# Two more state buffers, one ring buffer fewer, and a new placement of the lower products in a graph-plus-scan kernel on one core

## The chip, the core and the metric

The kernel runs on one core of one Trainium2 chip. The core has five engines that run their own instruction lists and meet only at semaphores: PE (TensorE, matrix products; its weight loads are shown as PEld), DVE (VectorE), ACT (ScalarE), POOL (GpSimd) and SP (SyncE, which here only issues DMA transfers). The metric is the device time of one execution in microseconds (us). The profile is of one execution, whose engines' own span is a little shorter than its device time.

## The reference, cut to what matters

Two graph layers over the same dense 8192 x 8192 matrix `adj`, whose nonzero pattern is symmetric but whose values are not; `x` is 8192 x 128. The second layer ends in a selective scan over the 8192 rows with 256 channels and 16 states for each channel.

```python
h = max(layernorm(x), 0)
D = adj.sum(axis=1); d = (D + 1e-9) ** -0.5
x = x + relu((adj * d[:, None] * d[None, :]) @ h @ W.T + b)          # layer 0
h = max(layernorm(x), 0)
h = layernorm(relu(adj @ h @ gcn_w + gcn_b)) * ln_g + ln_b           # layer 1
xz = h @ w_in; xc, z = xz[:, :256], xz[:, 256:]
u = silu(causal 4-tap convolution of xc + conv_b)
dbc = u @ w_xp                                    # 8 ranks, 16 of B, 16 of C
dt = softplus(dbc[:, :8] @ w_dt + b_dt)
for t in range(8192):                             # state: 256 channels x 16
    hst = exp(dt[t][:, None] * -exp(A_log)) * hst + dt[t][:, None] * B[t] * u[t][:, None]
    ys[t] = hst @ C[t]
x = x + ((ys + u * D_skip) * silu(z)) @ w_out
```

## The kernel before, in words

Nodes lie in 8 strips of 1024 rows. `adj` is laid out on the host in blocks of 256 source nodes by 1024 rows, 1 MB each, two 128-source pieces of 1024 columns. All loads of blocks go through a ring of buffers, `ring`, on SP's queue, in the order of the list `loads` (lines 110 to 119), each waiting for the last user of its buffer.

Three passes follow each other. **Pass A** reads the whole matrix: DVE adds all blocks of a strip for the degrees, PE takes the products of layer 0 whose sources are already scaled. **Pass B** reads the upper blocks from the last strip back; each piece is split by ACT (`high_part`, L1126 and L1129) and DVE (`low_part`, L669 and L674) into a high and a low part, and PE (`split_product`, L914) takes the products of both layers, twelve matmuls for a piece. For each strip DVE finishes layer 0 (`complete`), POOL makes the scale factors (`norm_scale`), and ACT writes the normalised input of layer 1 (`layer1_input`, L1072) between two pieces, after piece number 7 of that strip (L1173). **Pass C** reads the lower blocks for layer 1 and holds the scan; the change is nearly all here.

Pass C works on 16 chunks of 512 rows. Time is counted in slots: slot `g = 16 k + n` scans state `n` of chunk `k`. Before slot 0 there are lead slots from -24 on without scans, and after slot 255 a tail. In every slot, in each engine's own list:

- PE broadcasts one row of B to all partitions for the next slot (`L975`, the step named b below), sums finished states into `y_ps` with an identity matrix (`L984`, four states that were added up before; in the last three chunks `L995`, pairs), then runs the chunk's small products (`gcn` L1004, transpose L1021, the four steps `xz0` to `xz3` L1032 and L1036, `dbc` L1044, `dt` L1054, `out` L1013), and at last some products of the lower blocks (`c_products`, L954). A unit of these is one matmul of 128 sources by 512 rows; a load is four units.
- DVE multiplies b by `dt * u` (L752) and runs two scans of 512 elements (L819), 128 channels each, into a state buffer `hs[g % HSB]`; beside it bias, statistics, split, skip, residual (L762 to L802) and, at a chunk's handover, the sum of its lower products (L736 to L743).
- ACT copies the last column of the scans (L1193), makes the exponentials two slots ahead (L1201), and evacuates PE's small products.
- POOL multiplies the state buffer by C (L531). Four states that belong together (a quad) are summed thus: for the first three quads of a chunk, after the product of state 3, 7 or 11 POOL issues a DMA that adds two buffers onto the two before them (L541, 1 MB, accumulating), and after the product of state 6, 10 or 14 it waits for that DMA and adds the remaining two (L537). The last quad is added by POOL alone (L546, L550). POOL also does the products `dt * u` (L519) and the gate (L524).

Which small product stands in which slot is set by the stage constants of lines 70 to 74: a stage with the number s of chunk k stands in slot 16 k + s. PE sums quad n of a chunk in slot 4 n + `QSUM[n]` of that chunk, so 9, 13, 17 and 19, and DVE may reuse a state buffer `HSB` slots after its scan, if PE has summed it (first buffer of a quad) or POOL has added it (the others; L810 to L816). The units are dealt out by the loop of lines 169 to 180: evenly, as many as the rest of the units over the rest of the slots, so two or three in each. The state buffers lie in pairs, three pairs in the arena and two in the ring buffers that pass C doesn't use.

SP's list in pass C holds, for every second slot, a load of two rows of C, broadcast (L461), which waits for POOL's products up to slot g - 1 (L459), and behind it the block loads whose buffer was last used up to that slot.

## Time and profile before

| | us |
|---|---|
| median of 3 runs (lowest, highest) | 2566.11 (2565.34, 2566.75) |
| profiled execution, device time | 2564.81 |
| its span, first to last instruction | 2563.0 |
| pass C with its lead, from the first L954 to the end | 1399 to 2563 |
| first product for a scan (slot 0) | 1458.2 |
| chunks 2 to 12 | 1592 to 2340 |
| chunks 13 to 15, to the end of the last scan | 2340 to 2545 |

Busy shares of the whole span mix three passes, so the sections below read stretches. An instruction's row gives its start and duration in us, the engine, the line, what it writes and reads, and in square brackets how long the engine sat idle before it and which instruction ended that. In the views of waits a row is one pair of a waiting line and the line that ended the wait, with the sum, the count and the longest.

### The profile page before, as it was taken

The page shows a single profiled execution, that of the slowest core. Times are in us where ns is not written, and L with a number is a line of the kernel's source. Part 1 is how long each engine was busy: PE and PEld are TensorE (multiplying, and loading weights), DVE is VectorE, ACT ScalarE, POOL GpSimd, SP SyncE. Part 2 cuts the span into 40 slices and gives each one's busy share as a digit, 9 for nine tenths or more (in the row PEclk, how much of TensorE's full clock was granted, in tenths as well). Part 3 has the DMA queues.
Part 4 walks back from the last instruction along what each step waited for, and adds up shares of the span by engine and source line. Part 5 has one row for each costly group of instructions (what it writes and reads, how often), then busy time and mean ns, then how long its engine had stood idle before and what let it go on. Part 6 is the DMA issues. An engine that isn't in the chain of part 4 may idle for free.

```text
span 2563.0 us, 21769 instructions
## 1 busy us (share of the span) xinstructions
PE 2206.2 (86%) x6736; PEld 1245.0 (49%) x6736; DVE 1995.6 (78%) x1999; ACT 971.5 (38%) x1696; POOL 1031.7 (40%) x550
## 2 busy tenths in 40 slices
PE   0337788999999999999999889899998899989866
PEld 0112334444447777878787334444444444444333
DVE  7899998897545666565655389989988899889886
ACT  0000000000014555455544455555555555555552
POOL 1101110111000000000000288888988899889665
PEclk9968899999999999999999999999999999999898
DMA  9999999999757555565554688988888888886221
GB/s 392 408 414 421 421 416 388 398 400 356 260 232 250 208 208 204 194 213 192 189 195 165 232 260 278 277 264 276 275 274 263 258 279 277 269 257 215 71 75 41
DMA packets 133090, 683.36 MB, mean 267 GB/s; under 512 B 14928, under 2 KB 15728, under 8 KB 80880
## 3 DMA queue, kind: packets, MB, share of 16 engines
q1 hardware_dynamic: 110592, 604.02, 63.0%
q0 software_dynamic: 5616, 40.90, 7.9%
q10 hardware_dynamic: 16768, 37.05, 3.9%
q8 instruction: 56, 0.92, 0.1%
q14 instruction: 58, 0.48, 0.1%
HBM read 624.76 MB, written 16.25 MB: 250 GB/s over the span
## 4 chain that ended last, share of the span: by engine, by line
PE 47%; POOL 23%; DMA 11%; issue 10%; DVE 7%; ACT 2%; POOLq 0%; ACTq 0%; SPq 0%; DVEq 0%
PE ps L914 19%; PE ps L833 14%; POOL arena L531 9%; DMA ring<-adj 6%; PE ps L954 6%; POOL ring L531 6%; DVE arena L655 4%; DMA arena<-adj 4%; PE ps L1032 3%; PE ps L984 2%; POOL arena L537 2%; POOL ring L537 1%; POOL arena L519 1%; POOL rstd L490 1%; POOL arena L546 1%
## 5 line engine op out<-in xcount | busy, mean ns | idle before, releaser
L914 PE MATMUL ps<-adj_parts,h_parts 128*128 128x512 f32 x2592 | 599.7, 393 | 11.7 <-ACT adj_parts L1129 11.4
L914 PEld LDWEIGHTS ps<-adj_parts,h_parts 128*128 128x128 f32 x2592 | 489.3, 189 | 119.5 <-ACT adj_parts L1129 13.9
L954 PE MATMUL ps<-ring,diag_h 128*128 128x512 f32 x1152 | 538.1, 599 | 0.0
L655 DVE TENSOR_TENSOR arena<-arena,ring 128x2048 f32<-128x2048 f32 x180 | 412.3, 2291 | 60.1 <-DMA ring<-adj 49.7
L833 PE MATMUL ps<-ring,arena 128*128 128x512 f32 x824 | 379.6, 619 | 56.0 <-DMA ring<-adj 56.0
L531 POOL TENSOR_TENSOR arena<-arena 128x1024 f32<-128x1024 f32 x156 | 373.6, 2401 | 90.9 <-ACT state L1193 90.4
L819 DVE TENSOR_TENSOR_SCAN arena<-arena,state,ps 128x512 f32<-128x512 f32 x312 | 381.8, 1265 | 26.9 <-PE ps L984 16.9
L674 DVE TENSOR_TENSOR adj_parts<-ring,adj_parts 128x1024 fp32r<-128x1024 f32 x216 | 264.2, 1225 | 97.9 <-ACT adj_parts L1129 87.0
L1201 ACT ACTIVATE arena<-arena,a_sb 128x512 f32<-128x512 f32 x512 | 338.5, 709 | 0.5
L752 DVE TENSOR_TENSOR ps<-arena,ps 128x1024 f32<-128x1024 f32 x256 | 309.8, 1210 | 37.0 <-PE ps L975 37.0
L954 PEld LDWEIGHTS ps<-ring,diag_h 128*128 128x128 f32 x1152 | 219.9, 194 | 240.2 <-issue 236.0
L486 POOL TENSOR_SCALAR nmr<-mv 128x8 f32<-128x8 f32 (+1 forms) x32 | 23.9, 746 | 757.4 <-DVE mv L580 756.1
L833 PEld LDWEIGHTS ps<-ring,arena 128*128 128x128 f32 x824 | 162.0, 199 | 266.2 <-issue 266.2
L1129 ACT ACTIVATE adj_parts<-ring 128x1024 fp32r<-128x1024 f32 x216 | 226.7, 1052 | 113.8 <-PE ps L914 111.8
L819 DVE TENSOR_TENSOR_SCAN ring<-arena,state,ps 128x512 f32<-128x512 f32 x200 | 244.8, 1265 | 16.9 <-PE ps L984 11.0
L531 POOL TENSOR_TENSOR ring<-ring,arena 128x1024 f32<-128x1024 f32 x100 | 239.3, 2401 | 45.8 <-ACT state L1193 45.3
L975 PE MATMUL ps<-parts,pick 96*128 96x512 f32 x256 | 172.4, 674 | 92.9 <-DVE arena L819 58.1
L500 POOL TENSOR_TENSOR rstd<-base,minus_half 128x8 f32<-128x8 f32 x8 | 13.1, 1636 | 550.6 <-DVE base L606 550.6
L1072 ACT ACTIVATE arena<-arena,nmr,rstd 128x128 f32<-128x128 f32 x128 | 51.9, 481 | 457.0 <-POOL nmr L493 457.0
L669 DVE TENSOR_TENSOR h_parts<-arena,h_parts 128x256 fp32r<-128x256 f32 x108 | 45.7, 423 | 136.5 <-ACT h_parts L1126 136.1
L975 PEld LDWEIGHTS ps<-parts,pick 96*128 96x128 f32 x256 | 48.7, 190 | 197.3 <-issue 192.7
L855 PE MATMUL ps<-ones,arena 128*128 128x1 f32 x128 | 23.4, 312 | 122.9 <-DVE arena L657 122.9
(108 smaller groups left out, 2215.4 us busy)
## 6 DMA issues: line engine op xcount, KB each, us to landing
ring<-adj SPq DMA_DIRECT2D x452, 1024.0 KB, 9.2
arena<-c_scratch SPq DMA_DIRECT2D x128, 512.0 KB, 5.1
diag_h<-adj SPq DMA_DIRECT2D x32, 1024.0 KB, 12.6
arena<-adj SPq DMA_DIRECT2D x28, 1024.0 KB, 16.6
arena<-arena POOLq DMA_DIRECT2D x16, 1024.0 KB, 11.8
arena<-x ACTq DMA_DIRECT2D x16, 512.0 KB, 7.6
arena<-ring POOLq DMA_DIRECT2D x8, 1024.0 KB, 12.3
ring<-ring POOLq DMA_DIRECT2D x8, 1024.0 KB, 11.5
```

What stands on the lines that cost most here:

```text
L531: nc.gpsimd.tensor_tensor(buf, buf, c_row, ALU.mult).then_inc(mult_done, 1)
L537: nc.gpsimd.tensor_tensor(first, first, second, ALU.add).then_inc(quad_done, 1)
L655: nc.vector.tensor_tensor(acc, acc, v, ALU.add).then_inc(adds_done, 1)
L674: nc.vector.tensor_tensor(halves(adj_parts[:, buf, 1, :]), piece_of(slot_block(slot_of[q]), a), halves(adj_parts[:, buf, 0, :].bitcast(F32 ...
L752: nc.vector.tensor_tensor(dbu_ps[g % 2], w[k % 2], b_ps[g % 2].unsqueeze(1).to_broadcast([P, HALVES, T]), ALU.mult)\
L819: nc.vector.tensor_tensor_scan(hs[g % HSB][:, h, :], da[g % 3][:, h, :], dbu_ps[g % 2][:, h, :], state[:, h, n:n + 1], ALU.mult, ALU.add). ...
L833: last = nc.tensor.matmul(acc[:, c, :], tile_of(h, JT * s + a), blk[:, (c * JT + a) * MM:(c * JT + a + 1) * MM], start=start and a == 0, s ...
L914: last = nc.tensor.matmul(acc[:, c, :], h_parts[:, blk % 2, layer, h_part, a * F:(a + 1) * F], adj_parts[:, buf, adj_part, c * MM:(c + 1) ...
L954: last = nc.tensor.matmul(acc_c[k % 2] if k >= 2 else y_ps[:, k, :], tile_of(h1, PJ * p + j), blk[:, j * T:(j + 1) * T], start=first and j ...
L975: nc.tensor.matmul(b_ps[(g + 1) % 2], pick[:, nn:nn + 1].to_broadcast([KP, P]), pv[0:KP, :], start=True, stop=True).then_inc(b_ready, 1)
L1129: nc.scalar.activation(halves(adj_parts[:, buf, 0, :]), piece_of(slot_block(slot_of[q]), a), ACT.Copy).then_inc(hi_ready, 1)
L1201: last = nc.scalar.activation(da[(g + 2) % 3][:, h, :], dt[k % 2][:, h, :], ACT.Exp, scale=a_sb[:, h, n:n + 1])
```

## The change

The state buffers grow from ten to twelve (`HSB`), and the ring of pass C shrinks from five block buffers to four (`RING_C`); the freed ring buffer becomes the sixth pair of state buffers. PE's sums of quads stand later: in slots 11, 15, 18 and 20 of the chunk instead of 9, 13, 17 and 19. Skip, gate, residual and store stand one slot later. The stages from `gcn` to normalising and transposing stand one to two slots earlier, and the four `xz` steps stand in slots -13, -11, -9 and -8 instead of -12 to -9. In the lead, four units fewer stand ahead of the first `gcn`; chunk 0's SiLU of u follows its `xz1` at once; its product `dt * u` is taken by DVE in place of POOL. The split of DVE stands behind the scans of its slot instead of before them. A handover is taken three slots after the last unit instead of two. In pass B, ACT's `layer1_input` stands after piece 9 instead of 7 for all strips but the first of them.

The units of pass C are no longer dealt out evenly: `small_us(g)` adds up fixed costs of the small products of a slot, and each slot gets units in proportion to `SLOT_US` less that sum.

```diff
-RING_C = 5
+RING_C = 4
-HSB = 10
+HSB = 12
-GCN, BIAS, STATS, AGGREGATE, NORMALISE = -24, -23, -22, -18, -17
-TRANSPOSE, XZ, SILU, DBC, SPLIT = -13, -12, -8, -7, -6
+GCN, BIAS, STATS, AGGREGATE, NORMALISE = -26, -25, -23, -19, -18
+TRANSPOSE, XZ, SILU, DBC, SPLIT = -14, (-13, -11, -9, -8), -8, -7, -6
-QSUM, NSUM = (9, 9, 9, 7), 6
-LOAD_X1, SKIP, GATE, OUT, RESIDUAL, STORE = 22, 20, 21, 30, 31, 32
+QSUM, NSUM = (11, 11, 10, 8), 6
+LOAD_X1, SKIP, GATE, OUT, RESIDUAL, STORE = 22, 21, 22, 30, 32, 33
+SLOT_US = 4.2
...
-    products[FIRST_SLOT - 1] = units[2][:ahead] + units[3][:ahead] + units[0]
+    products[FIRST_SLOT - 1] = units[2][:ahead] + units[3][:PJ] + units[0]
...
+    def small_us(g):
+        us = 0.25
+        for stage, cost in ((GCN, 1.2), (TRANSPOSE, 0.5), (XZ[0], 3.7), (XZ[1], 3.7), (XZ[2], 1.1), (XZ[3], 1.1),
+                            (DBC, 2.0), (DT, 0.3), (DT + 1, 0.3), (OUT, 2.3)):
+            us += cost if chunk_at(g, stage) is not None else 0
+        return us + 1.75 * sum(chunk_at(g, DS // QUADS * n + QSUM[n]) is not None for n in range(QUADS))
...
-        due += (len(rest) - n - due) / (end - g) if g > DBC else n < len(units[1])
+        if g > DBC:
+            room = sum(max(SLOT_US - small_us(h), 0) for h in range(g, end))
+            due += (len(rest) - n - due) * max(SLOT_US - small_us(g), 0) / room
+        else:
+            due += n < len(units[1])
...
-                handover[k] = g + 2
+                handover[k] = g + 3
...
                 k = chunk_at(g, WEIGHTED_U)
-                if k is not None:
+                if k:
...
+                if chunk_at(g, WEIGHTED_U) == 0:
+                    dve.wait_ge(dt_ready, 1)
+                    nc.vector.tensor_tensor(w[0], dt[0], u[0], ALU.mult).then_inc(w_ready, 1)
...
-                    if m == 7:
+                    if m == (7 if n == 1 else 9):
                         layer1_input(n)
...
+                        if (c, k) == (1, 0):
+                            silu_u(0)
```

On PE, in slots 1 to 5 of the third chunk, the order before was this (a row of L975 begins a slot, L984 is a quad's sum, L1021 the transpose, L1032 an `xz` step of four taps, L954 the units):

```order
L975 MATMUL ps<-parts,pick 128x512
L984 MATMUL ps<-arena,ident 128x512 x2
L954 MATMUL ps<-ring,diag_h 128x512 x2
L975 MATMUL ps<-parts,pick 128x512
L954 MATMUL ps<-ring,diag_h 128x512 x2
L975 MATMUL ps<-parts,pick 128x512
L984 MATMUL ps<-ring,ident 128x512 x2
L1021 MATMUL ps<-ident,arena 128x128 x4
L954 MATMUL ps<-ring,diag_h 128x512 x3
L975 MATMUL ps<-parts,pick 128x512
L1032 MATMUL ps<-arena,w_conv 128x512 x4
L954 MATMUL ps<-ring,diag_h 128x512 x2
```

and with the change, where the same steps have the lines L990, L999, L1036, L1047 and L969, for slots 1 to 4:

```order
L990 MATMUL ps<-parts,pick 128x512
L969 MATMUL ps<-ring,diag_h 128x512 x4
L990 MATMUL ps<-parts,pick 128x512
L999 MATMUL ps<-arena,ident 128x512 x2
L1036 MATMUL ps<-ident,arena 128x128 x4
L969 MATMUL ps<-ring,diag_h 128x512 x2
L990 MATMUL ps<-parts,pick 128x512
L1047 MATMUL ps<-arena,w_conv 128x512 x4
L990 MATMUL ps<-parts,pick 128x512
L999 MATMUL ps<-arena,ident 128x512 x2
L969 MATMUL ps<-ring,diag_h 128x512 x2
L990 MATMUL ps<-parts,pick 128x512
```

The two `xz` steps no longer stand in neighbouring slots and have no units beside them; the sum of the third quad and the transpose moved to slot 2, and slot 1 has four units.

On PE, slots 10 to 13 of the same chunk, before (L1054 is a `dt` step):

```order
L975 MATMUL ps<-parts,pick 128x512
L954 MATMUL ps<-ring,diag_h 128x512 x2
L975 MATMUL ps<-parts,pick 128x512
L1054 MATMUL ps<-parts,wdt_parts 128x512
L954 MATMUL ps<-ring,diag_h 128x512 x3
L975 MATMUL ps<-parts,pick 128x512
L1054 MATMUL ps<-parts,wdt_parts 128x512
L954 MATMUL ps<-ring,diag_h 128x512 x2
L975 MATMUL ps<-parts,pick 128x512
L984 MATMUL ps<-ring,ident 128x512 x2
L954 MATMUL ps<-ring,diag_h 128x512 x3
```

and with the change (L1069 is the `dt` step):

```order
L990 MATMUL ps<-parts,pick 128x512
L969 MATMUL ps<-ring,diag_h 128x512 x3
L990 MATMUL ps<-parts,pick 128x512
L999 MATMUL ps<-ring,ident 128x512 x2
L1069 MATMUL ps<-parts,wdt_parts 128x512
L969 MATMUL ps<-ring,diag_h 128x512 x2
L990 MATMUL ps<-parts,pick 128x512
L1069 MATMUL ps<-parts,wdt_parts 128x512
L969 MATMUL ps<-ring,diag_h 128x512 x4
L990 MATMUL ps<-parts,pick 128x512
L969 MATMUL ps<-ring,diag_h 128x512 x4
```

The units of these four slots grew from ten to thirteen, and the quad sum moved from slot 13 to slot 11.

On PE, in the lead, from `dbc` of chunk 0 to the first b, before:

```order
L1044 MATMUL ps<-arena,wx_sb 104x512 x2
L954 MATMUL ps<-ring,diag_h 128x512 x2
L1054 MATMUL ps<-parts,wdt_parts 128x512
L954 MATMUL ps<-ring,diag_h 128x512 x2
L1054 MATMUL ps<-parts,wdt_parts 128x512
L954 MATMUL ps<-ring,diag_h 128x512 x8
L975 MATMUL ps<-parts,pick 128x512
```

and with the change:

```order
L1059 MATMUL ps<-arena,wx_sb 104x512 x2
L969 MATMUL ps<-ring,diag_h 128x512 x3
L1069 MATMUL ps<-parts,wdt_parts 128x512
L969 MATMUL ps<-ring,diag_h 128x512 x4
L1069 MATMUL ps<-parts,wdt_parts 128x512
L969 MATMUL ps<-ring,diag_h 128x512 x11
L990 MATMUL ps<-parts,pick 128x512
```

Between `dbc` and the first b there are now 18 units instead of 12. POOL's list keeps its order around the accumulating transfers: three products between the issue and the add at states 7 to 10, three products and the gate at states 3 to 6.

## Rows read from the trace of the kernel before

**Rows 1.** The page's first line, and what the engines did in all.
```profile
span 2563.0 us, 21769 instructions
PE 2206.2 (86%) x6736; PEld 1245.0 (49%) x6736; DVE 1995.6 (78%) x1999; ACT 971.5 (38%) x1696; POOL 1031.7 (40%) x550
```

**Rows 2.** Busy time by stretch: chunks 2 to 12, then 13 to 15.
```profile
core 0: us, PE busy (x) PEld busy (x) DVE busy (x) ACT busy (x) POOL busy (x), PEclk, DMA share, GB/s
1592.00:2340.00 748.00, 678.12 (x1812) 322.11 (x1812) 677.28 (x682) 419.12 (x770) 664.59 (x339) 0.96 0.87 272
2340.00:2545.10 205.10, 157.40 (x383) 72.15 (x384) 180.68 (x166) 95.82 (x183) 136.64 (x66) 0.90 0.22 74
```

**Rows 3.** Waits of DVE in chunks 2 to 12: total us, times, longest.
```profile
DVE ps L752 <- PE ps L975: 27.6, 27, 2.4
DVE arena L819 <- PE ps L984: 16.9, 6, 4.2
DVE ring L819 <- PE ps L984: 6.6, 4, 2.9
```

**Rows 4.** Waits of POOL in chunks 2 to 12.
```profile
POOL arena L531 <- ACT state L1193: 28.2, 22, 3.0
POOL ring L531 <- ACT state L1193: 18.6, 15, 3.0
POOL arena L537 <- DMA arena<-arena: 8.2, 6, 2.5
POOL ring L537 <- DMA ring<-ring: 7.0, 3, 3.0
...
POOL arena L537 <- DMA arena<-ring: 2.5, 2, 1.7
POOL ring L537 <- DMA ring<-arena: 2.5, 2, 1.8
```

**Rows 5.** The 33 accumulating transfers of line L541, chunks 2 to 12.
```profile
DMA to landing us min/median/max: 9.3/11.9/14.0
```

**Rows 6.** POOL in time order, one transfer after state 7, and its add.
```profile
1768.19 0.87 POOL L541 DMA_DIRECT2D ring<-arena  x1 [0.30 <-POOL arena L531]
1768.80 2.65 POOL L531 TENSOR_TENSOR arena<-arena 128x1024 f32<-128x1024 f32 x1
1773.71 4.74 POOL L531 TENSOR_TENSOR arena<-arena 128x1024 f32<-128x1024 f32 x2 [2.26 <-ACT state L1193]
1780.24 2.36 POOL L537 TENSOR_TENSOR ring<-ring 128x1024 f32<-128x1024 f32 x1 [1.79 <-DMA ring<-arena]
```

**Rows 7.** Waits of DVE in chunks 13 to 15, up to 2541 us.
```profile
DVE arena L796 <- PE ps L995: 7.6, 2, 4.7
DVE arena L743 <- PE ps L954: 3.1, 1, 3.1
DVE ps L752 <- PE ps L975: 2.8, 2, 1.6
DVE arena L802 <- PE ps L1013: 2.1, 2, 1.0
```

**Rows 8.** PE and DVE in time order at the end.
```profile
2541.83 10.46 PE L995 MATMUL ps<-arena,ident 128*128 128x512 f32 x24
2542.03 0.69 DVE L802 TENSOR_TENSOR arena<-ps,arena 128x512 f32<-128x512 f32 x1 [4.06 <-PE ps L1013]
```

**Rows 9.** ACT and PE in time order in pass B, one strip.
```profile
915.64 0.49 ACT L1072 ACTIVATE diag_h<-arena,nmr,rstd 128x128 f32<-128x128 f32 x1 [1.43 <-POOL nmr L493]
...
920.45 14.80 PE L914 MATMUL ps<-adj_parts,h_parts 128*128 128x512 f32 x56 [1.90 <-ACT adj_parts L1129]
```

**Rows 10.** Waits of PE in pass B, from 777 to 1400 us.
```profile
PE ps L914 <- ACT adj_parts L1129: 11.4, 6, 1.9
```

**Rows 11.** PE and DVE in time order at the end of the lead.
```profile
1450.84 7.03 PE L954 MATMUL ps<-ring,diag_h 128*128 128x512 f32 x16
1457.31 0.79 PE L975 MATMUL ps<-parts,pick 96*128 96x512 f32 x1
...
1458.21 1.23 DVE L752 TENSOR_TENSOR ps<-arena,ps 128x1024 f32<-128x1024 f32 x1 [3.04 <-PE ps L975]
```

**Rows 12.** The 108 block loads of L431 in chunks 2 to 12.
```profile
DMA to landing us min/median/max: 5.3/8.7/14.0
```

More of the change, by code:

```diff
@@ L115, in build @@
         pairs_of[k] = pairs_of[k][BPS // 2:] + pairs_of[k][:BPS // 2]
-    loads += [("C", k, p) for k in (2, 3) for p in pairs_of[k][:BPS // 2]]
+    loads += [("C", k, p) for k, n in ((2, BPS // 2), (3, 1)) for p in pairs_of[k][:n]]
     loads += [("C", k, p) for k in (0, 1) for p in pairs_of[k]]
-    loads += [("C", k, p) for k in (2, 3) for p in pairs_of[k][BPS // 2:]]
+    loads += [("C", k, p) for k, n in ((2, BPS // 2), (3, 1)) for p in pairs_of[k][n:]]
     loads += [("C", k, p) for k in range(4, NCH) for p in pairs_of[k]]
@@ L161, in build @@
     ahead = BPS // 2 * PJ
-    products[FIRST_SLOT - 1] = units[2][:ahead] + units[3][:ahead] + units[0]
-    rest = units[1] + units[2][ahead:] + units[3][ahead:] + [unit for k in range(4, NCH) for unit in units[k]]
+    products[FIRST_SLOT - 1] = units[2][:ahead] + units[3][:PJ] + units[0]
+    rest = units[1] + units[2][ahead:] + units[3][PJ:] + [unit for k in range(4, NCH) for unit in units[k]]
+    QUADS = DS // 4
+    def small_us(g):
[4 more added lines that the diff above has]
+        return us + 1.75 * sum(chunk_at(g, DS // QUADS * n + QSUM[n]) is not None for n in range(QUADS))
     handover = {0: FIRST_SLOT}
-    end = DS * (NCH - 1) + GCN - 1
+    end = DS * (NCH - 1) + GCN - 2
     n, due = 0, 0.0
     for g in range(FIRST_SLOT, end):
-        due += (len(rest) - n - due) / (end - g) if g > DBC else n < len(units[1])
+        if g > DBC:
[3 more added lines that the diff above has]
+            due += n < len(units[1])
         while due >= 1 - 1e-6 and n < len(rest):
@@ L173, in build @@
             last = (p, j) == (pairs_of[k][-1], PJ - 1)
-            if k > 3 and g < handover.get(k - 2, end) or last and g + 2 < DS * (k - S1B) + GCN + 6:
+            if k > 3 and g < handover.get(k - 2, end) or last and g + 3 < DS * (k - S1B) + GCN + 6:
                 break
@@ L186, in build @@
     for g in range(FIRST_SLOT, LAST_SLOT):
-        for stage, kinds in ((GCN, ["gcn"]), (OUT, ["out"]), (TRANSPOSE, ["tr"]), (XZ, ["xz0"]), (XZ + 1, ["xz1"]),
-                             (XZ + 2, ["xz2"]), (XZ + 3, ["xz3"]), (DBC, ["dbc"]), (DT, ["dt0"]),
+        for stage, kinds in ((GCN, ["gcn"]), (OUT, ["out"]), (TRANSPOSE, ["tr"]), (XZ[0], ["xz0"]), (XZ[1], ["xz1"]),
+                             (XZ[2], ["xz2"]), (XZ[3], ["xz3"]), (DBC, ["dbc"]), (DT, ["dt0"]),
                              (DT + 1, ["dt1"])):
@@ L778, in _ @@
                     aggregate(CT)
-                k = chunk_at(g, SPLIT)
-                if k is not None:
-                    dve.wait_ge(bc_high, k + 1)
-                    low = parts[k % 2][LOW:KD, :]
-                    nc.vector.tensor_tensor(low, misc_of("dbc", k)[LOW:KD, :], low.bitcast(F32), ALU.subtract)\
-                        .then_inc(misc_free, 1)
                 for h in range(HALVES):
@@ L820, in _ @@
                                                      state[:, h, n:n + 1], ALU.mult, ALU.add).then_inc(scan_done, 1)
+                k = chunk_at(g, SPLIT)
+                if k is not None:
+                    dve.wait_ge(bc_high, k + 1)
+                    low = parts[k % 2][LOW:KD, :]
+                    nc.vector.tensor_tensor(low, misc_of("dbc", k)[LOW:KD, :], low.bitcast(F32), ALU.subtract)\
+                        .then_inc(misc_free, 1)
+                if chunk_at(g, WEIGHTED_U) == 0:
+                    dve.wait_ge(dt_ready, 1)
+                    nc.vector.tensor_tensor(w[0], dt[0], u[0], ALU.mult).then_inc(w_ready, 1)
         @block.tensor
@@ L1186, in evacuate, with silu_u @@
                     .then_inc(misc_free, 1)
+            def silu_u(k):
+                evacuated(act, "xz1", k)
+                nc.scalar.activation(u[k % 2], cv, ACT.Silu).then_inc(u_ready, 1)
             for g in range(FIRST_SLOT, LAST_SLOT):
@@ L1234, in _ @@
                 for c in range(2 * HALVES):
-                    k = chunk_at(g, XZ + c)
+                    k = chunk_at(g, XZ[c])
                     if k is None:
@@ L1246, in _ @@
                 if k is not None:
-                    evacuated(act, "xz1", k)
-                    nc.scalar.activation(u[k % 2], cv, ACT.Silu).then_inc(u_ready, 1)
+                    if k:
+                        silu_u(k)
                     evacuated(act, "xz3", k)
```

5 lines of the change are left out of this document (2 added, 3 removed).

## The prediction

> **What bounds the kernel now.** I read the page's first part, then busy time by stretch, then the waits of DVE and of POOL inside one stretch, then single instructions of POOL in time order. The page alone names PE, busy for 86% of the span [rows 1]; that is a mean over three passes, and nearly the whole change lies in pass C, so the stretch decides. In chunks 2 to 12, eleven chunks in 748.00 us or 68.0 us for a chunk, PE is busy for 678.12, DVE for 677.28 and POOL for 664.59 us [rows 2]: 61.6, 61.6 and 60.4 us for a chunk. Three engines at nine tenths, none full: what is lost, some 6 us for a chunk, is lost in how they wait for each other, and the question is which waits are cause and which only follow.
>
> DVE's waits show the two places that the change is aimed at. Its product L752 waited 27.6 us for b, and its scans 16.9 + 6.6 us for the sum of a quad [rows 3]. The first comes from PE's full slots (two `xz` steps in neighbouring slots with units beside them), the second from the third quad's sum, for which PE waits for POOL. Together they are 51.1 us, 4.6 for a chunk.
>
> POOL's waits say whether that can be had. It waited 28.2 + 18.6 = 46.8 us for the state copy that follows a scan, and 8.2 + 7.0 + 2.5 + 2.5 = 20.2 us for its own accumulating transfers [rows 4]: 4.3 and 1.8 us for a chunk, 6.1 in all. Without them its list takes 68.0 - 6.1 = 61.9 us. The first sort looks as if a faster DVE would remove it. One transfer in time order says otherwise [rows 6]: issued at 1768.19, and the add that needs it starts at 1780.24, 12.05 us later. Between them POOL had three products, 2.65 + 4.74 us, and sat idle for 2.26 (state) and 1.79 (transfer). Had the states been there at once, the products would have ended 2.26 us earlier and the add would have started at the same moment, with 4.05 us of waiting for the transfer. So the transfer's landing, 11.9 us in the median of 33 [rows 5], is a floor that DVE's waits hide behind. I take POOL's cycle with this floor, not DVE's arithmetic, as the bound of chunks 1 to 12.
>
> **The change, part by part**, against the profiled execution's 2564.81 us, which is 1.3 us below the median of the three runs.
>
> *POOL's cycle in chunks 1 to 12.* POOL's list is not shortened (only chunk 0's `dt * u` leaves it). The three products after state 7 take 2.65 + 4.74 = 7.4 us and start 0.6 us after the issue, 8.0 in all [rows 6]; with the transfer at 11.9 POOL must wait 11.9 - 8.0 = 3.9 us there. After state 3 there are three products and the gate, four operations of 2.46 us, 10.4 with the issue: 1.5 us of forced wait. After state 11 five such operations and the scale factors lie in between and nothing is forced. So 5.4 of the 6.1 us stay whatever DVE does, and 0.7 us for a chunk can go: over 12 chunks a gain of 8 us. What DVE's two waits lose (rows 3) comes back as waits at the quads.
>
> *The transfer itself.* Units in slots 10 to 13 grow from ten to thirteen, and with POOL further behind DVE this is where the transfer after state 7 now runs. Three units are three quarters of a 1 MB block, 0.8 MB; at the 272 GB/s of this stretch [rows 2] that is 2.9 us if all of it goes ahead of the transfer, nothing if it doesn't. I take 1.0 us, nearer to nothing, as the block is only moved from a neighbouring slot: 12 chunks cost 12 us. The bounds come from the extremes of the landing [rows 5]. At 9.3 us everywhere the forced waits would be 1.3 and 0, so 4.8 us for a chunk gained, 58 us; at 14.0 they would be 6.0 and 3.6, so 3.5 us for a chunk lost, 42 us. My value for both items is 8 - 12, a loss of 4 us.
>
> *Twelve buffers and later sums.* They let DVE run further ahead of POOL, which is given back at every chunk if POOL is the bound, and is kept once, at the end of chunk 12, where the quads on POOL end. The third quad's sum moves by one slot (17 to 18), 68.0 / 16 = 4.3 us; with two slots, the buffers' own step, it would be 8.5, with none 0. I take 4 us gained.
>
> *Chunks 13 to 15* have no accumulating transfers, POOL is busy for 136.64 of 205.10 us [rows 2], and DVE's waits are real there. Skip waited 7.6 us for the pairs' sum in its own slot, the last handover 3.1, L752 2.8 and residual 2.1 [rows 7], 15.6 in all. Each of them gets a slot more: skip and residual by their stage, the handover by its third slot, b by the spread `xz` steps and the units that end three slots earlier. Of skip's longest wait, 4.7 us, a slot of 3.7 us (1.21 for L752, 2.45 for the scans) hides all but 1.0. I take 14.6 us gained, with bounds of 8 and 15.6. The wait of 4.06 us for `out` in the last slot is not counted: PE ran from 2541.83 for 10.46 us of pair sums without a break [rows 8], and that is what the end waits for.
>
> *Lead.* DVE's first product waited for b until 1458.21, and b stood behind eight units of 7.03 us, 0.88 each [rows 11]. Between `dbc` and b there are six units more, 5.3 us later; four fewer stand ahead of the first `gcn`, 3.5 us earlier. That is 1.8 us lost; DVE's `dt * u` in place of POOL's is off this path while PE comes last, so the bound above is nothing gained.
>
> *Pass B.* PE waited 1.9 us in each of six strips for ACT, 11.4 in all [rows 10], after ACT had waited 1.43 us for POOL's factors ahead of `layer1_input` [rows 9]. Two pieces later the factors are there. Five strips by 1.43 us are 7.2 us gained; at most 9.5, the whole wait.
>
> *The ring of four* I cost at nothing. A load is now issued when the buffer of four blocks ago is free, so three blocks, twelve units, cover it. The fastest twelve stand in slots 10 to 13, thirteen units in four slots, about 13 us with b; landing takes 8.7 us in the median, 14.0 at worst [rows 12]. PE had no wait for a block in this stretch. If the cover is gone, PE stands for one or two us in a slot where DVE waits for POOL anyway. Split, handovers and SiLU elsewhere lie on engines that wait.
>
> Sum: -4 + 4 + 14.6 - 1.8 + 7.2 = 20.0 us gained, 2564.8 - 20.0 = 2544.8 for a profiled execution, and with the 1.3 us **2546 us**.
>
> **A rule weighed.** The landing of the transfers varies from 9.3 to 14.0 us [rows 5] while SP's loads run beside them. The Trainium skill, DMA: Bandwidth & Descriptors, Queues, rings and completion order, says that each DMA engine takes turns between the queue rows it has work for, a packet at a time. By that rule the number of blocks that wait in SP's row doesn't matter to POOL's row, the landing stays at 11.9 and the 12 us above fall away; by the row's spread they don't quite. No row before shows a transfer under the new deal.
>
> **Rivals.**
>
> *Landing unchanged.* The transfer after state 7 keeps its 11.9 us, since the loads before it kept the engines 0.87 busy already [rows 2]. Then 12 us more are gained: 2534. For it: the same bytes move in the same chunk. Against: the spread in rows 5.
>
> *The waits of DVE are the bound after all.* If transfers land sooner once PE and DVE run evenly, POOL follows, and a chunk comes down to POOL's 61.9 us plus what DVE's own extras leave, say 64: 12 x 4 = 48 us in place of the 4 lost, 2494; with all transfers at 9.3 us, 2484. For it: three engines at 61 us. Against: in rows 6 the add follows the transfer, not the state.
>
> *Slower: the transfers stretch.* Place: the accumulating transfers after states 3 and 7, whose add heads POOL's list while PE's sum and DVE's reuse wait behind. With bursts of units in slots 0, 1, 10, 12 and 13 and loads that SP lets go together when POOL passes, the landing goes toward 14.0: 42 us lost in place of 4 gives 2546 + 38 = 2584. It decides from 2 us for a chunk, that is from 1 us on both transfers beyond what I took.
>
> *Nothing to measure.* Chunks 13 to 15 gain only 8 us and the transfers take 1 us more: about 2564.
>
> **Chances.** Forecast (2538 to 2556) 0.42; landing unchanged (2526 to 2538) 0.23; DVE the bound (2484 to 2526) 0.14; nothing to measure (2561 to 2571) 0.10; slower 0.11. A measurement of this kernel tells 0.2%, some 5 us, from no change. The first three count as faster, 0.79; 0.10 the same; 0.11 slower. The range of 8 in 10 leaves out most of the slower case and the far half of the DVE case: 2508 to 2566.
>
> **What would show it.** In the profile after: the add behind a transfer still starts with its landing after state 7, and POOL's waits move from the state copy to the transfer, their sum near 6 us for a chunk; DVE's wait for b is nearly gone while its wait at the quads grows; chunks 1 to 12 near 68 us, chunks 13 to 15 together 14 us shorter; five of six waits of PE in pass B near 0.5 us; the first L752 some 2 us later than its pass B end would give. The prediction is wrong if POOL's waits in chunks 2 to 12 fall well under 5 us for a chunk, or if PE waits for blocks.

## The result: a third of the forecast

After the change the kernel takes 2560.6 us (median of 18 runs), against 2570.4 us before (18 runs on the same chip); the ratio is 0.9974, with a 95% interval from 0.9963 to 0.9986, so about 6.7 us faster (the two medians are 9.8 us apart, the means of the same runs 7.1). The forecast was 20 us. The profiled execution of after took 2565.95 us, five more than its median, and so the two profiled spans hardly differ; they are good for saying where the time moved, stage by stage, and the ratio for how much it was.

The head of the page of after, and busy time by stretch (chunks 2 to 12, then 13 to 15), the lines that answer to [rows 1, 2]:

```profile
span 2564.1 us, 21768 instructions
PE 2202.8 (86%) x6736; PEld 1242.6 (48%) x6736; DVE 1998.2 (78%) x2000; ACT 970.2 (38%) x1696; POOL 1027.8 (40%) x549
...
1583.90:2348.70 764.80, 679.39 (x1809) 322.91 (x1810) 678.23 (x679) 417.98 (x772) 663.86 (x342) 0.96 0.85 265
2348.70:2541.60 192.90, 144.33 (x344) 65.21 (x343) 180.39 (x165) 95.39 (x181) 139.31 (x63) 0.90 0.24 81
```

The work is the same, to a few us on each engine, but eleven chunks now take 764.80 us where they took 748.00. Chunks 13 to 15 went from 205.10 to 192.90. Stage by stage, from the starts of the same instructions in both traces (minus is time saved; the times are rounded one by one):

| Stage | before, us | after, us | measured | on record |
|---|---|---|---|---|
| up to the end of pass B | 1399.0 | 1386.3 | -12.7 | -7.2 |
| lead, to DVE's first product | 59.2 | 62.7 | +3.5 | +1.8 |
| chunk 0 | 63.5 | 66.1 | +2.6 | 0 |
| chunks 1 to 12 | 818.2 | 833.6 | +15.4 | 0 (-8 +12 -4) |
| chunks 13 to 15 | 205.1 | 193.0 | -12.2 | -14.6 |
| after the last scan | 17.9 | 22.5 | +4.5 | 0 |
| span | 2563.0 | 2564.1 | +1.1 | -20.0 |

The waits of DVE, POOL and PE in chunks 2 to 12 (total us, times, longest) are the lines that answer to [rows 3, 4]:

```profile
DVE ps L765 <- POOL arena L532: 49.9, 11, 6.6
DVE ps L765 <- PE ps L990: 22.5, 19, 4.3
...
POOL arena L550 <- DMA arena<-ring: 29.5, 7, 5.6
POOL arena L550 <- DMA arena<-arena: 29.1, 6, 5.9
POOL ring L550 <- DMA ring<-ring: 26.2, 7, 5.6
...
PE ps L969 <- DMA ring<-adj: 54.0, 15, 6.7
```

POOL's waits for the state copy, 46.8 us before, are gone altogether; its waits for its own accumulating transfers went from 20.2 to 29.5 + 29.1 + 26.2 = 84.8 us, 7.7 for a chunk. DVE no longer waits for the quads at all. It waits once a chunk for POOL's `dt * u` (L532) of the chunk that begins, and PE waits for blocks. The landing that answers to [rows 5], of the 33 transfers of L554, and one of them after state 7 in POOL's time order, as in [rows 6]:

```profile
DMA to landing us min/median/max: 9.8/13.1/14.2
...
1840.41 0.88 POOL L554 DMA_DIRECT2D arena<-arena  x1 [0.30 <-POOL arena L544]
1841.01 4.98 POOL L544 TENSOR_TENSOR arena<-arena 128x1024 f32<-128x1024 f32 x2
1845.66 2.63 POOL L544 TENSOR_TENSOR ring<-ring,arena 128x1024 f32<-128x1024 f32 x1
1853.21 2.34 POOL L550 TENSOR_TENSOR arena<-arena 128x1024 f32<-128x1024 f32 x1 [4.91 <-DMA arena<-arena]
```

From issue to add it is 12.80 us here, three products without a gap, and then 4.91 us of nothing but the transfer. Before, it was 12.05 with the idle time split between state and transfer. So the question of chunks 1 to 12 is this landing.

### The profile page after: what moved, and what is told of

Same layout as the page of the kernel before. It is cut to its first block, busy times and chain, and to the rows that moved or that the text cites. A ratio compares the mean times of both kernels' runs of the same rounds, so it can differ in the third digit from the quotient of the medians.

```text
span 2564.1 us, 21768 instructions
## 1 busy us (share of the span) xinstructions
PE 2202.8 (86%) x6736; PEld 1242.6 (48%) x6736; DVE 1998.2 (78%) x2000; ACT 970.2 (38%) x1696; POOL 1027.8 (40%) x549
## 4 chain that ended last, share of the span: by engine, by line
PE 40%; POOL 30%; issue 12%; DMA 10%; DVE 6%; ACT 2%; POOLq 0%; ACTq 0%; SPq 0%; DVEq 0%
PE ps L929 21%; PE ps L848 14%; POOL arena L544 10%; POOL ring L544 10%; DMA ring<-adj 6%; DVE arena L668 5%; DMA arena<-adj 4%; POOL arena L550 2%; PE ps L969 2%; POOL arena L537 1%; POOL arena L559 1%; POOL arena L532 1%; POOL ring L550 1%; POOL ring L559 1%; ACT diag_h L1087 1%
## 5 line engine op out<-in xcount | busy, mean ns | idle before, releaser
L969 PE MATMUL ps<-ring,diag_h 128*128 128x512 f32 x1152 | 559.3, 620 | 66.2 <-DMA ring<-adj 64.1
L969 PEld LDWEIGHTS ps<-ring,diag_h 128*128 128x128 f32 x1152 | 224.1, 199 | 324.9 <-issue 239.4
L544 POOL TENSOR_TENSOR arena<-arena 128x1024 f32<-128x1024 f32 x130 | 313.6, 2470 | 61.5 <-ACT state L1212 61.4
L823 DVE TENSOR_TENSOR_SCAN arena<-arena,state,ps 128x512 f32<-128x512 f32 x260 | 318.0, 1264 | 8.4 <-issue 0.2
L823 DVE TENSOR_TENSOR_SCAN ring<-arena,state,ps 128x512 f32<-128x512 f32 x252 | 308.3, 1265 | 8.6
L544 POOL TENSOR_TENSOR ring<-ring,arena 128x1024 f32<-128x1024 f32 x126 | 302.7, 2445 | 16.5 <-ACT state L1212 16.5
L990 PE MATMUL ps<-parts,pick 96*128 96x512 f32 x256 | 197.7, 772 | 44.5 <-DVE ring L823 23.0
L513 POOL TENSOR_TENSOR rstd<-base,minus_half 128x8 f32<-128x8 f32 x8 | 13.1, 1636 | 550.1 <-DVE base L619 550.1
L848 PE MATMUL ps<-diag_h,arena 128*128 128x512 f32 x256 | 113.2, 601 | 6.4 <-DVE arena L627 6.4
## 6 DMA issues: line engine op xcount, KB each, us to landing
ring<-adj SPq DMA_DIRECT2D x452, 1024.0 KB, 11.1
diag_h<-adj SPq DMA_DIRECT2D x32, 1024.0 KB, 12.7
arena<-arena POOLq DMA_DIRECT2D x13, 1024.0 KB, 13.1
arena<-ring POOLq DMA_DIRECT2D x13, 1024.0 KB, 13.1
ring<-ring POOLq DMA_DIRECT2D x13, 1024.0 KB, 13.1
```

The source lines that it names most:

```text
L544: nc.gpsimd.tensor_tensor(buf, buf, c_row, ALU.mult).then_inc(mult_done, 1)
L823: nc.vector.tensor_tensor_scan(hs[g % HSB][:, h, :], da[g % 3][:, h, :], dbu_ps[g % 2][:, h, :], state[:, h, n:n + 1], ALU.mult, ALU.add). ...
L848: last = nc.tensor.matmul(acc[:, c, :], tile_of(h, JT * s + a), blk[:, (c * JT + a) * MM:(c * JT + a + 1) * MM], start=start and a == 0, s ...
L969: last = nc.tensor.matmul(acc_c[k % 2] if k >= 2 else y_ps[:, k, :], tile_of(h1, PJ * p + j), blk[:, j * T:(j + 1) * T], start=first and j ...
L990: nc.tensor.matmul(b_ps[(g + 1) % 2], pick[:, nn:nn + 1].to_broadcast([KP, P]), pv[0:KP, :], start=True, stop=True).then_inc(b_ready, 1)
```

## The experiments

Three theories stood against each other. Theory 1: POOL's cycle is held by the landing of the transfers after states 3 and 7, and the change made these land later. Theory 2: DVE's new wait for `dt * u` is the cost. Theory 3: the ring of four starves PE and eats the gain. The ratio of each run is to the kernel before on the same chip.

**What holds chunks 1 to 12.** Run e1 puts POOL's first two adds of a chunk one state later (7 and 11 in place of 6 and 10), behind the issue of the next transfer, and counts the three landings of a chunk apart. The edit, shortened:

```
-  if k < QUAD_CHUNKS and n % 4 == 2 and n >= 6:     # ahead of the issue
+  if k < QUAD_CHUNKS and n in (7, 11, 14):          # behind the issue
-      pool.wait_ge(quad_in, 16 * (q - k + 1))
+      pool.wait_ge(quad_in[q % 4], 16 * (k + 1))    # one semaphore per quad
```

> The changed kernel with POOL's two first adds behind the accumulating transfers one state later (states 7 and 11 in place of 6 and 10; three semaphores count the landings apart). Theory 1 (POOL's cycle in chunks 1 to 12 is held by the landing of these transfers, 7.7 us of waits per chunk in the changed kernel's trace): the cover grows from three products to four and a bit, about 15 us, the waits of POOL for transfers fall from 85 us in chunks 2 to 12 to under 25 us, and the kernel gains 30 to 60 us on the changed one (2500 to 2530 us). Theory 2 (DVE's wait for the next chunk's dt*u is the cost, 50 us): POOL's waits fall, but that wait stays and the time changes by under 10 us. Theory 3 (the ring of four starves PE, 54 us of waits for blocks): the time changes by under 10 us and PE's waits for blocks grow.

It took 2477.3 us, ratio 0.9642 (0.962 to 0.9663): 92 us below the kernel before and, by the medians, some 83 below the changed one, more than theory 1 had said. Chunks 1 to 12 took 749.5 us. Busy time in chunks 2 to 12, the landing of the transfers, and POOL's time order around the same place (state 7's transfer, the add of state 3's):

```profile
1578.70:2265.20 686.50, 656.96 (x1808) 311.14 (x1807) 674.42 (x681) 421.77 (x769) 663.21 (x341) 1.00 0.91 294
...
DMA to landing us min/median/max: 9.6/12.1/14.3
...
1802.76 0.88 POOL L549 DMA_DIRECT2D arena<-arena  x1 [0.30 <-POOL arena L544]
1803.69 2.35 POOL L555 TENSOR_TENSOR ring<-ring 128x1024 f32<-128x1024 f32 x1
1806.00 4.80 POOL L544 TENSOR_TENSOR arena<-arena 128x1024 f32<-128x1024 f32 x2
1810.77 2.35 POOL L544 TENSOR_TENSOR ring<-ring,arena 128x1024 f32<-128x1024 f32 x1
1813.65 2.37 POOL L544 TENSOR_TENSOR ring<-ring,arena 128x1024 f32<-128x1024 f32 x1 [0.53 <-ACT state L1212]
1816.32 0.88 POOL L549 DMA_DIRECT2D arena<-ring  x1 [0.30 <-POOL ring L544]
1816.93 2.67 POOL L555 TENSOR_TENSOR arena<-arena 128x1024 f32<-128x1024 f32 x1
```

The transfer issued at 1802.76 is asked for at 1816.93, 14.17 us later, and it has landed: no wait in front of L555. In all, POOL's two groups of waits for transfers sum to 0.5 us, from 84.8. Now DVE, busy for 674.42 of 686.50 us, is the bound, and its waits in the stretch sum to 0.9 us. The landing itself hardly moved (12.1 in the median); it only left the path.

Run e2 moves `dt * u` one slot earlier (`WEIGHTED_U = -4` in place of `-3`):

> The changed kernel with dt*u of the next chunk asked of POOL one slot earlier (four slots ahead of the chunk in place of three). Theory 1: DVE's wait of 50 us in chunks 2 to 12 for this product shrinks by more than half, but DVE then waits for POOL elsewhere, as POOL's cycle is unchanged; the time stays within 8 us of the changed kernel. Theory 2: the time falls by 25 to 50 us. Theory 3: within 8 us.

2561.1 us, ratio 0.9982 (0.9965 to 0.9999), as the changed kernel; chunks 1 to 12 took 831.6 us. DVE's waits in chunks 2 to 12:

```profile
DVE ps L765 <- PE ps L990: 40.4, 27, 3.7
...
DVE ps L765 <- POOL arena L532: 5.6, 6, 3.0
```

The wait of 49.9 us is nearly gone and the time is the same. Theory 2 falls: DVE was early, and found another place to wait in. Run e6 takes the kernel before and sets `RING_C = 4`:

> The kernel before with a ring of four blocks in place of five, nothing else. Theory 1: PE's waits for blocks appear (some 50 us in sum), but PE is then late for nothing that POOL's cycle waits for, and the time stays within 8 us of before. Theory 3: those waits delay the units and with them the chunk's first steps or DVE's b: slower by 15 to 40 us, and the landing of the accumulating transfers hardly moves.

2565.7 us, ratio 0.9988 (0.997 to 1.0006), and 818.2 us in chunks 1 to 12, as before. PE had no wait for a block worth a row either, so what was expected under both theories missed: the waits for blocks come only with the rest of the change. In the changed kernel they cost nothing that shows: run e13 below has none of them, in place of 54.0 us, and a chunk without its two landings takes the same 43.8 us. Theory 3 falls as the cause here, though run e14 suggests that such waits can cost time.

Does the add's place help without twelve buffers? Run b1 does the same edit to the kernel before:

> The kernel before (ten state buffers, quads summed nine slots on) with POOL's two first adds one state later, as in the run that took 83 us off the changed kernel. If the landing of the accumulating transfers alone held chunks 1 to 12, whatever the buffers, the same 60 to 90 us go here (2480 to 2510 us). If ten buffers close a second loop through the same add (the add, PE's sum of the quad at slot 9, DVE's scan ten states on, POOL's next product), the 20 us of POOL's waits for transfers go and as much or more comes back as DVE's and PE's waits for the quads, about 4 us for an add that starts 4 us later: between 2550 and 2610 us, and twelve buffers are then the condition of the gain.

2570.9 us, ratio 1.0005 (0.9989 to 1.0021). POOL's waits in chunks 2 to 12:

```profile
POOL arena L531 <- ACT state L1193: 42.2, 27, 3.2
POOL ring L531 <- ACT state L1193: 26.8, 20, 3.2
...
POOL arena L542 <- DMA arena<-arena: 0.5, 1, 0.5
```

The waits for transfers went from 20.2 to 0.5 us and came back as 69.0 us of waits for the state. PE's sums of the quads wait 45.6 us for the later add there. So with ten buffers a second loop seems to run through the same add (POOL's add, PE's sum, DVE's reuse of the buffer, POOL's next product), as long as the first; this is read from the waits, and no run opens that loop by itself. Neither the later add alone (b1) nor twelve buffers alone (e12 below) gains anything; which of the change's other parts e1 needs was not tried.

**Which part made the transfers land later.** Five runs undo or isolate parts. Run e4 deals the units out evenly again (`due += (len(rest) - n - due) / (end - g)`); e7 has `HSB = 10`, `RING_C = 5`, `QSUM = (9, 9, 9, 7)` and keeps the rest; e10 is e7 with even dealing; e11 puts the small units from `GCN` to `XZ` back in their old slots; e12 is the kernel before with only `HSB = 12`, `RING_C = 4` and the later `QSUM`.

> The changed kernel with the lower products of the scan stage dealt out evenly over the slots, as before the change, in place of by the room of each slot; everything else of the change stays. Theory 1 in the form that the dealing sends the block loads in bursts and so lengthens the landing of the accumulating transfers: landing 11.9 us in place of 13.1, POOL's waits for them near 5.5 us per chunk in place of 7.7, time 15 to 25 us below the changed kernel. Theory 1 in the form that the longer landing comes from something else (the ring of four): within 5 us of the changed kernel or slower by up to 10. Theory 2: within 5 us. Theory 3: PE's waits for blocks shrink or grow with the bursts; time moves with them, by up to 50 us.

> The changed kernel with ten state buffers, a ring of five blocks and the quads at their old slots; the dealing by room, the lead, the moved small units and pass B stay. If the change lost in chunks 1 to 12 because twelve buffers or the later quads make the accumulating transfers land later: landing near 11.9 us, chunks 1 to 12 at 800 to 820 us in place of 834, time 2535 to 2550 us. If the later landing has another cause (the small units moved, the order of the loads): landing near 12.8 us, DVE waits for the quads again, and the time is 2560 to 2585 us.

> The kernel with ten buffers, ring of five, old quad slots and even dealing, so of the change only the lead, the moved small units and pass B are left. With the dealing by room this stood at 853 us in chunks 1 to 12 (before: 818). If the dealing by room cost that: 815 to 822 us there and 2550 to 2560 us in all. If the moved small units (input of the chunk two slots earlier, its four products spread over six slots) cost it: 845 to 865 us there, landing after state 3 near 14 us, 2580 to 2600 us in all.

> The changed kernel with the small units of a chunk back in their old slots (input at -24, products at -12 to -9); twelve buffers, ring of four, later quads and the dealing by room stay. If the moved small units made the landing later and so lost the change's gain in chunks 1 to 12: landing near 12 us, 800 to 818 us there in place of 834, 2530 to 2547 us in all. If not: 825 to 840 us there, within 8 us of the changed kernel.

> The kernel before with twelve buffers, the ring of four that pays for them and the later quads, nothing else. On record: with the landing as before, POOL keeps the 5.4 us of waits per chunk that the landing forces and loses the rest, 0.7 us a chunk: chunks 1 to 12 near 810 us, and chunks 13 to 15 some 12 to 15 us shorter, 2540 to 2550 us in all. If twelve buffers by themselves make the accumulating transfers land later (12.5 us and more): 825 to 835 us there, 2560 to 2575 us in all.

The mean landings after states 3 and 7, over chunks 1 to 12, and what they leave of a chunk. The times are from four chips, on which the kernel before took 2563.7 to 2570.4 us, so the ratio is what compares kernels:

| Kernel | time, us | ratio (interval) | chunks 1 to 12 | landing 3 + 7 | chunk less both |
|---|---|---|---|---|---|
| before | 2570.4 | 1 | 818.2 | 11.6 + 11.7 | 44.9 |
| after | 2560.6 | 0.9974 (0.9963 to 0.9986) | 833.6 | 12.5 + 13.1 | 43.8 |
| e4, even dealing | 2575.7 | 1.0024 (1.0006 to 1.0041) | 847.6 | 14.1 + 12.7 | 43.8 |
| e7, ten buffers | 2591.7 | 1.0082 (1.0061 to 1.0103) | 853.1 | 13.7 + 12.2 | 45.1 |
| e10, ten and even | 2571.2 | 1.0025 (1.0009 to 1.0042) | 840.1 | 13.1 + 11.5 | 45.4 |
| e11, old slots | 2550.7 | 0.9938 (0.9913 to 0.9962) | 818.7 | 12.2 + 12.3 | 43.7 |
| e12, buffers alone | 2588.3 | 1.0093 (1.0068 to 1.0119) | 844.0 | 13.4 + 13.4 | 43.6 |

The guess that the dealing by room sends loads in bursts was wrong with twelve buffers: it saves 14 us there, and costs 13 with ten (853.1 against 840.1). Twelve buffers by themselves cost 26 us in chunks 1 to 12, where 8 were to be gained, and moving the small units costs 15. Several expectations were missed: e4, e7, e10 and e12 took times outside what either form of theory 1 had given them, and e11 lies 4 us outside its first. The last column is the point: in these kernels with twelve buffers a chunk is 43.6 to 43.8 us and the two landings (with ten, waits for the state come on top). There each microsecond of landing is a microsecond of the chunk.

**Why they land later.** Runs e8 and e9 leave the second half, and then seven eighths, of each block unloaded from chunk 4 on.

> The changed kernel with the second half of each block of the adjacency matrix left unloaded from chunk 4 on (the products run on what stands in the ring), so 0.5 MB in place of 1 MB a block. If the accumulating transfers land late because they share the DMA engines with the block loads: landing falls from 12.8 us to 8 to 10, POOL's waits for them from 85 us in chunks 2 to 12 to under 20, and the time to 2470 to 2510 us. If their landing is their own work: it stays above 12 us, only PE's waits for blocks go, and the time stays within 10 us of the changed kernel.

> The changed kernel with seven eighths of each block of the adjacency matrix left unloaded from chunk 4 on (0.13 MB in place of 1 MB). Halving the blocks took 0.7 us off the landing of the accumulating transfers, much less than expected. If what is left is still the blocks (they are issued in bunches next to these transfers): landing falls to 6 to 8 us, POOL's waits for transfers to under 10 us in chunks 2 to 12, the time to 2460 to 2500 us. If the landing is the transfer's own work on the engines and the path to memory: it stays above 11 us and the time within 10 us of the kernel with halved blocks (2535 us).

With half blocks 2535.5 us, ratio 0.9868 (0.9846 to 0.989): landings of 11.6 + 12.1, a much smaller step than expected. With an eighth 2500.0 us, ratio 0.9747 (0.9714 to 0.978): 10.6 + 9.9, still above the 6 to 8 expected. The C rows, 0.5 MB each, are loaded as before; that they make the rest was not tried. Less the landings a chunk is 43.8 us in both. The packets in the trace say what changed: the transfer's own packets keep the 16 engines busy for 5.0 to 5.3 us in every kernel, but its first packet starts on average 3.0 us after the issue at state 7 in e9, 3.5 in before and 5.0 in after.

What stands in front shows in the issues of SP, first of before around the transfer of [rows 6] (issued at 1768.19), then of after around the one at 1840.41 shown above:

```profile
1767.95 0.34 SPq L461 DMA_DIRECT2D arena<-c_scratch  x1
1773.67 0.37 SPq L431 DMA_DIRECT2D ring<-adj  x1
```

```profile
1840.17 0.32 SPq L474 DMA_DIRECT2D arena<-c_scratch  x1
1840.58 0.39 SPq L444 DMA_DIRECT2D ring<-adj  x1
```

SP's list holds each block behind a C row that waits for POOL's product of an odd state, and that same product lets POOL issue its transfer. Before, the block at 1773.67 went 5.5 us after the transfer. After, it goes 0.2 us after it, 1.0 MB in the same moment. Near the issue at state 7 (0.7 us ahead to 1.5 behind) SP started 1.6 loads on average before, C row included, 2.2 after and 2.1 in e12. The kernels of the table that dealt otherwise go the same way: after state 3 it was 1.3 loads before and 1.9 to 2.0 in e4, e7 and e10, with landings of 11.6 and of 13.1 to 14.1 us. A rival would be that busy compute engines delay the transfer. Run e9 speaks against it: DVE and POOL do the same work there in less time (DVE is busy for 676.03 of 708.90 us), and the first packet starts 2 us sooner. Runs e13 and e14 test this by moving loads: the same blocks at other moments (the edits, shortened).

```
 for g in slots:                                   # e13: ahead of the C row that waits for POOL
+    if DS <= g < DS * QUAD_CHUNKS and g % 4 == 0:
+        while q < len(loads) and block_end.get(last_in_slot[q], g) <= g + 1:
+            load(q); q += 1
...
+    if DS <= g < DS * QUAD_CHUNKS and g % 4 < 2:  # e14: held until the next C row
+        continue
```

> The changed kernel with SP's block loads moved apart from the accumulating transfers: in chunks 1 to 12 the blocks of slots 4, 5, 8, 9, 12, 13, 0 and 1 are issued ahead of the C row that waits for POOL's states 3, 7, 11 and 15, so with the row of two states earlier. Over five kernels with twelve buffers a chunk took 43.5 to 43.9 us plus the landings after states 3 and 7. If those landings are long because SP, held by POOL's product, issues its blocks in the same moment as POOL its transfer: the first packet starts near 2.5 us after the issue in place of 4 to 5, the landings fall by 1 to 2 us each, chunks 1 to 12 to 785 to 810 us in place of 834, and the time to 2510 to 2540 us. If it is the amount of loading in the chunk that counts, wherever issued: landings within 0.4 us of 12.8, time within 8 us of the changed kernel, or slower where SP now waits for PE.

> The changed kernel with the same blocks held back instead: those of slots 0, 1, 4, 5, 8, 9, 12 and 13 go out with the C row of two states later, a state and a half after the accumulating transfer. By the first account the transfer starts before them and lands 1 to 2 us sooner each, chunks 1 to 12 at 785 to 815 us, unless PE now stands for blocks (its waits for them over 100 us) and makes b late. By the second account: landings as before and the time 5 to 40 us slower for PE's waits.

> The changed kernel with POOL's adds one state later (2477 us by itself) and the block loads issued earlier as well. With the adds later, POOL waited for 0.5 us of transfers in chunks 2 to 12 and DVE was busy for 674 of 686.5 us there; so the landing no longer counts and the time stays within 5 us of 2477 us, or is a few us slower where SP waits for PE.

e13 took 2524.3 us, ratio 0.9804 (0.9776 to 0.9833), 36 us below the changed kernel by the medians, with the same loads and 802.2 us in chunks 1 to 12. Landings 11.1 + 11.9, and the chunk less both 43.8 us again. The first packets start 3.1 and 4.3 us after the issue in place of 4.0 and 5.0, later than the 2.5 expected. The landing of the transfers in chunks 2 to 12, and POOL's waits for them:

```profile
DMA to landing us min/median/max: 8.9/11.5/14.2
...
POOL arena L554 <- DMA arena<-arena: 19.0, 8, 6.0
POOL arena L554 <- DMA arena<-ring: 18.2, 6, 6.4
POOL ring L554 <- DMA ring<-ring: 15.5, 6, 5.3
```

e14 took 2554.8 us, ratio 0.9935 (0.9916 to 0.9954). The landing after state 7 fell to 9.7 us and its first packet to 2.5, but the landing after state 3 rose to 13.1, where 1 to 2 us less were expected. There the first packet starts 5.2 us after the issue, against 4.0 in after, though no block goes out within those few microseconds. On average 2.25 blocks sent earlier are still on their way at that issue, against 0.5 in after; but before it was 1.2, with a landing of 11.6 us, so what holds this one stays open. And a chunk less both landings is 45.0 us here, 1.2 more than in the others: PE stands for blocks, and DVE for PE's b (waits in chunks 2 to 12).

```profile
PE ps L971 <- DMA ring<-adj: 62.4, 20, 6.7
...
DVE ps L767 <- PE ps L992: 48.4, 23, 5.8
```

So with the same loads the landings move with the moment at which they go (by -1.4 and -1.2 us in e13, +0.6 and -3.4 in e14), and with the same moments they move with the size (e8, e9). That blocks sent in the same moment as the transfer hold it is borne out at both states by e13 and at state 7 by e14; the transfer after state 3 in e14 is an exception. e15, e1 and e13 together, took 2481.6 us, ratio 0.9653 (0.9631 to 0.9676), as e1 within the spread: with the adds late, the landing no longer counts.

Why more blocks are ready when POOL passes is in part seen, in part argued. POOL's product of a state starts on average 8.6 us after DVE's product of the same state before, 12.2 in e12 and 13.3 after (chunks 2 to 12): with twelve buffers DVE does run further ahead of POOL, and PE feeds it. That a block's buffer has therefore been free for some time, so that SP waits for POOL alone, is argued.

**Pass B alone.** Run e5 gives the kernel before only the edit in ScalarE's order (`if m == (7 if n == 1 else 9)`).

> The kernel before with ScalarE's layer-1 input of pass B at piece 9 in place of 7 in all strips but the first, nothing else. The sum on record gave this edit 7.2 us (the waits of PE for ScalarE from 11.4 us to 0.5 each five times less what follows anyway); the stage account of the two profiled runs gives 12.7 us by the time pass B ends. If the account is the edit's own: pass B ends 10 to 13 us earlier and the time falls by as much, 2557 to 2560 us. If the rest of the change (the leaner lead) made part of the 12.7: 6 to 8 us, 2562 to 2564 us.

2556.1 us, ratio 0.9956 (0.9937 to 0.9974), 11.3 us less (6.7 to 16.2), and DVE's first product 12.8 us earlier in the trace. So the 12.7 us are the edit's own, and by the medians this one line brings more than the whole change nets.

## Why the prediction was wrong

The bound was named rightly: the add starts with its transfer's landing [rows 6], POOL's waits moved from the state to the transfer, and e1 takes these waits away and DVE's arithmetic appears as the next bound. The steps, one by one:

- *POOL's cycle.* 5.4 us of forced wait at the landings of before, with the cover of 10.4 and 8.0 us, fit: 7.7 us were measured at landings 0.9 and 1.4 us longer, and 5.4 + 2.3 = 7.7.
- *The transfer itself* is the step that failed. It allowed 1.0 us on the transfer after state 7 and none on that after state 3, because the block "is only moved from a neighbouring slot". What counted was not the slot but that POOL's product releases SP's blocks and the transfer at once (e13). Measured: +0.9 and +1.4, so 2.3 us for a chunk where 1.0 was charged, 28 us where 12 were. These 16 us are about the miss of 15.4 us in chunks 1 to 12. The slower rival had the mechanism, priced at its upper end (14.0 us), and was to decide from 1 us on both transfers beyond what was taken; with 0.9 and 0.4 beyond, the landings stayed just short of that, and the kernel came out a little faster.
- *What POOL's waits leave, +8, and twelve buffers once, +4*: a chunk less its landings fell from 44.9 to 43.8 us, some 12.6 us over twelve chunks, as much as both terms together; how it divides no run tells. The buffers alone brought a fall as large (43.6 in e12) and cost 26 us on balance, through the landing.
- *Chunk 0* was charged nothing and took 2.6 us more. DVE stands at its end for POOL's `dt * u` of the next chunk. In e2, where this wait is gone, chunk 0 took 61.5 us but the lead 66.9 in place of 62.7, so what stands behind the wait is open.

```profile
DVE ps L765 <- POOL arena L532: 4.5, 1, 4.5
```

- *Chunks 13 to 15*: 12.2 of the 14.6 us came, but 4.5 were given back behind the last scan. The prediction itself read that the end waits for PE's pair sums [rows 8], and then counted DVE's waits in full. After, skip waits 9.61 us for the last of them:

```profile
2546.41 7.03 PE L1010 MATMUL ps<-arena,ident 128*128 128x512 f32 x16
...
2553.48 1.41 DVE L800 SCALAR_TENSOR_TENSOR arena<-arena,cols_sb,ps 128x512 f32<-128x512 f32 x2 [9.61 <-PE ps L1010]
```

- *Pass B*: 7.2 on record, with 9.5 as the most; 12.7 came. PE's waits for ACT fell from 11.4 [rows 10] to 3.7 us, 7.7, as worked out:

```profile
PE ps L929 <- ACT adj_parts L1144: 3.7, 6, 1.9
```

  The other 5 us is the products themselves: the 2592 matmuls of this line took 594.27 us of busy time in place of 599.36, at a mean granted clock of 1.00 in place of 0.99. The bound took the wait for the whole cost of a stall.
- *Lead*: 1.8 on record, 3.5 measured. PE now stands 1.9 us for ACT's `diag_h` there, a wait that before does not show and that the four units more ahead of the first `gcn` may have covered.
- *The ring of four* was said to bring PE no wait, and "if PE waits for blocks" stood among the signs of error. It waits 54.0 us. The cover that was named (DVE waits for POOL anyway) held in after, as e13 without these waits has the same chunk less landings; in e14, with 45.0 in place of 43.8 us, it seems not to have held.
- *DVE's waits* were to come back at the quads; they came at `dt * u`, the first thing in a chunk that POOL makes for DVE. The wait for b, to be nearly gone, went from 27.6 only to 22.5 us. Where a queue is behind, the wait shows at the first consumer of it, and moving that consumer (e2) moves only the wait.
- *The rule weighed*: by the Trainium skill, DMA: Bandwidth & Descriptors, Queues, rings and completion order, each DMA engine takes turns between the queue rows it has work for, packet by packet. The prediction drew from it that the number of blocks in SP's row does not matter to POOL's transfer. The landings do not bear that out: the same transfer after state 7 lands at 9.9 us in e9 and 11.9 in e13 in place of 13.1. Taking turns could make a transfer run slower beside waiting blocks; but it also starts later, 5.0 us after its issue in after, against 3.0 in e9 and 4.3 in e13. Whether that delay is in the engines' order or in how the transfer is prepared, no run here tells.

The terms that missed were not of one sign: 15.4 + 2.6 + 1.7 + 2.4 + 4.5 us worse than on record, 5.5 better, and that is the 21 us between the forecast and the profiled execution. The 5.5 us in pass B were luck: without them little of the 6.7 us would be left.

## What to carry to other kernels

When an engine waits for its own transfer, count from issue to use and look first for a later place of use: one state later was worth 83 us here, more than the 36 us from a shorter landing (e13). It needs buffers that allow it: in the kernel before, with ten, the later add brought nothing (b1), and twelve buffers without it cost time (e12). If two queues are released by the same event, their transfers meet every time; try moving one of them by a step, and look at every transfer, as the direction matters (e13 against e14). A wait that vanishes from one row and appears in another with the time unchanged (e2, b1) is a follower: test by taking it away.

## What was not expected of the hardware

An accumulating transfer of 1 MB between on-chip buffers keeps the DMA engines busy for 5.0 to 5.3 us on average but lands 7.7 to 15.2 us after its issue (the extremes, both of e15); with seven eighths of the blocks gone it still takes 9.2 at the least, with C rows beside it. And TensorE's granted clock went with the waits: 1.00 of the upper level of 2.4 GHz in chunks 2 to 12 of e1, where 1808 matmul records took 656.96 us, against 0.96 and 679.39 us for 1809 in after, where PE stood for blocks and had just as much to do. In the runs between, 0.98 went with 666.92 us (e13). So 22 us of PE's busy time in this stretch of after went with the lower clock, and came off in e1, where PE's waits for blocks are 4.2 us.
